# A pairwise-interaction tower on one core: the quads of one chunk dealt anew, 50 to 49

### Which function is being tuned?

```python
def reference(dense_ctx, ids, tbl_0, ..., tbl_39, W_top1, b_top1, W_top2, b_top2, W_top3, L0_rec_W):
    e = jnp.stack([tbl_0[ids[:, 0]], ..., tbl_39[ids[:, 39]]], axis=1)    # (2048, 40, 32), f32
    i, j = np.triu_indices(40, k=1)                                        # 780 pairs of fields
    z = jnp.einsum('bke,kef,bkf->bk', e[:, i, :], L0_rec_W, e[:, j, :])    # W: (780, 32, 32)
    h = jnp.concatenate([z, dense_ctx], axis=1)                            # (2048, 780 + 16)
    h = jnp.maximum(h @ W_top1 + b_top1, 0.0)                              # 512 columns
    h = jnp.maximum(h @ W_top2 + b_top2, 0.0)                              # 256 columns
    return h @ W_top3                                                      # 1 column
```

### What does the change do?

The first pair of groups keeps its two quads with three mixed tiles. Each of the other four pairs deals its 28 products to seven blocks with six mixed tiles (`WINS`), and an eighth place takes a block of group 3 against group 0, so that one quad of each chunk is gone: 49 instead of 50, 196 instead of 200 in all. The bank of sums is still filled seven times a chunk (the seventh now with one quad), and the MLP has the same steps. The quads of the pair of groups 2 and 3 move behind three quads of group 4. A mixed tile is copied in runs of neighbouring fields. Weights from quad 10 on and the MLP weights are loaded once certain quads are multiplied; the first ScalarE copies into mixed tiles, the subtraction `rest(2, 1)` and the waits of the first two quads for those copies change their order; gathers that were due after 11 look-up units wait for all 16. `zs` becomes a ring of 12 slots for 14, and `eT` has six mixed slots for three. Left out of the diff below are re-sized tiles, the matching indices and blank lines.

```diff
--- before.py
+++ after.py
@@ -32,18 +32,49 @@
 MIXES = ((0, 1, 1, 1), (0, 0, 0, 1), (1, 1, 0, 0))
+WINS = {1: {0: (1, 2, 3, 4), 2: (1, 3, 4, 5), 3: (1, 4, 5, 6), 4: (1, 5, 6, 7), 5: (0, 1, 6, 7), 6: (0, 1, 2, 7), 7: (0, 1, 2, 3)},
+        2: {0: (1, 2, 3, 4), 1: (2, 3, 4, 5), 3: (2, 4, 5, 6), 4: (2, 5, 6, 7), 5: (0, 2, 6, 7), 6: (0, 1, 2, 7), 7: (0, 1, 2, 3)},
+        3: {1: (0, 2, 3, 4), 2: (0, 3, 4, 5), 3: (0, 4, 5, 6), 4: (0, 5, 6, 7), 5: (0, 1, 6, 7), 6: (0, 1, 2, 7), 7: (0, 1, 2, 3)},
+        4: {0: (1, 2, 3, 4), 1: (2, 3, 4, 5), 2: (3, 4, 5, 6), 4: (3, 5, 6, 7), 5: (0, 3, 6, 7), 6: (0, 1, 3, 7), 7: (0, 1, 2, 3)}}
+WIN_TILES = {p: [fields for mover, fields in wins.items() if mover < 2 * Q - 1] for p, wins in WINS.items()}
+MIX_SLOTS = 2 * Q - 2
+
+
+def runs_of(fields):
+
+    runs = []
+    for slot, field in enumerate(fields):
+        if runs and field == runs[-1][1] + runs[-1][2] and field % Q:
+            runs[-1][2] += 1
+        else:
+            runs.append([slot, field, 1])
+    return runs
+
+
+def pair_quads(p):
+
+    c, g = 2 * p, 2 * p + 1
+    if p == 0:
+        mix = [("mix", p, k) for k in range(len(MIXES))]
+        return [[(0, g, ("group", c)), (1, g, mix[2]), (2, c, mix[1]), (3, c, mix[1])],
+                [(0, c, ("group", g)), (1, c, mix[0]), (3, g, ("group", g)), (2, g, mix[2])]]
+    blocks = [(mover % Q, c + mover // Q, ("mix", p, WIN_TILES[p].index(fields)) if mover < 2 * Q - 1 else ("group", c))
+              for mover, fields in WINS[p].items()]
+    loser = next(mover for mover in range(Q) if mover not in WINS[p])
+    return [[blocks[-1]] + blocks[Q - 1:-1], [(loser, 3, ("group", 0))] + blocks[:Q - 1]]
+
+
 def plan_quads():
     quads = []
     for p in range(GROUPS // 2):
         c, g = 2 * p, 2 * p + 1
-        mix = [("mix", p, k) for k in range(len(MIXES))]
-        both = [[(0, g, ("group", c)), (1, g, mix[2]), (2, c, mix[1]), (3, c, mix[1])],
-                [(0, c, ("group", g)), (1, c, mix[0]), (3, g, ("group", g)), (2, g, mix[2])]]
         of_c = [[(r, c, ("group", other)) for r in range(Q)] for other in range(c)]
-        of_g = [[(r, g, ("group", other)) for r in range(Q)] for other in range(c)]
-        quads += of_c + of_g[:2] + both + of_g[2:]
+        of_g = [[(r, g, ("group", other)) for r in range(Q)] for other in range(c) if (g, other) != (3, 0)]
+        early = 1 if p == 1 else Q
+        quads += of_c[:Q - 1] + (pair_quads(1) if p == 2 else []) + of_c[Q - 1:] + of_g[:early]
+        quads += (pair_quads(p) if p != 1 else []) + of_g[early:]
     return quads
@@ -51,6 +82,8 @@
     if tile[0] == "group":
         return [tile[1] * Q + q for q in range(Q)]
+    if tile[1] > 0:
+        return [2 * tile[1] * Q + field for field in WIN_TILES[tile[1]][tile[2]]]
     return [(2 * tile[1] + side) * Q + q for q, side in enumerate(MIXES[tile[2]])]
@@ -85,15 +118,18 @@
+COPIES = [2 * len(MIXES)] + [sum(len(runs_of(fields)) for fields in WIN_TILES[p]) for p in range(1, GROUPS // 2)]
 MIXED = [[n for n in range(QUADS) if mixed_of(n) == p] for p in range(GROUPS // 2)]
 ROW_SLOTS, ET_SLOTS, PROD_SLOTS, IDS_SLOTS = 4, 14, 3, 3
 PAIR_BANKS = 3
+Z_SLOTS = 12
 TRANSPOSE_AHEAD = 1
 LOADS = [(0, 3), (3, 10), (10, 21), (21, 36), (36, QUADS)]
+LOAD_AT, MLP_LOAD_AT = [0, 5, 15], 25
 LAYERS = [(KT, M1), (M1, M2), (M2, 1)]
@@ -135,6 +171,8 @@
             starts = list(range(0, len(tile) - (at == 0), 2))
         else:
             starts = [0] + list(range(len(tile) % 2 + 2, len(tile) - 1, 2))
+            if (t, at) == (CHUNKS - 2, M1 + 1):
+                starts = [0]
         made += [tile[a:b] for a, b in zip(starts, starts[1:] + [len(tile)])]
     return made
@@ -160,7 +198,7 @@
     for t in range(1, CHUNKS):
         steps = batches(t, [("mlp", t - 1) + step for step in MLP_STEPS])
         hots = [h for h, (t_, _) in enumerate(HOTS) if t_ == t + 1]
-        twos = range(t * QUADS + 1, (t + 1) * QUADS, 2)
+        twos = [cycle[0] for cycle in CYCLES if t * QUADS <= cycle[0] < (t + 1) * QUADS]
         blocks = []
@@ -183,8 +221,8 @@
-UNITS_FROM = 7
-EARLY_AT = (41, 41, 43, 45, 47)
+UNITS_FROM = 6
+EARLY_AT = (40, 40, 42, 44, 46)
 SIDES = plan_sides()
@@ -259,7 +298,7 @@
 MIXED_AT = {t * QUADS + first_quad(2 * p + 1) - (2 if p == 0 else 0): (t, p) for t in range(CHUNKS) for p in range(GROUPS // 2)
             if (t, p) != (0, 0)}
-FIRST_MIXES = [(0, 0, 0, 1), (0, 1, 0, 3), (0, 2, 2, 4), (1, 0, 1, 2), (1, 0, 2, 4), (1, 1, 3, 4), (1, 2, 0, 2)]
+FIRST_MIXES = [(0, 0, 0, 1), (0, 1, 0, 3), (0, 2, 2, 4), (1, 2, 0, 2), (1, 1, 3, 4), (1, 0, 1, 2), (1, 0, 2, 4)]
 assert all({q for side_, k_, a, b in FIRST_MIXES if (side_, k_) == (side, k) for q in range(a, b)} ==
            {q for q in range(Q) if MIXES[k][q] == side} for side in range(2) for k in range(len(MIXES)))
@@ -270,6 +309,7 @@
 TWO_WORK, STEP_WORK, UNIT_WORK, PRODUCT_WORK = 4.25, 0.86, 0.62, 1.15
 FIRST_AHEAD, LAST_AHEAD = 23, 6
+QUIET_FROM = 11
 def plan_work():
@@ -307,7 +347,8 @@
 def units_due(k, m):
-    return math.floor(2 * UNITS * (1 + GATHERS_DUE[k * GATHERS + m] / (FIRST_AHEAD - 5)))
+    used = math.floor(2 * UNITS * (1 + GATHERS_DUE[k * GATHERS + m] / (FIRST_AHEAD - 5)))
+    return used if used <= QUIET_FROM else 2 * UNITS
 def wait(engine, semaphore, count):
@@ -457,11 +498,16 @@
                 t_, p_ = divmod(t * len(MIXED) + p - 1, len(MIXED))
                 wait(sp, multiplied, 2 * (t_ * QUADS + MIXED[p_][-1] + 1))
-                for k, sides in enumerate(MIXES):
+                for k, sides in enumerate(MIXES if p == 0 else []):
                     for side in range(2):
                         part = slice(EMB * sides.index(side), EMB * (sides.index(side) + sides.count(side)))
                         sp.dma_start(eT[part, ET_SLOTS + k, :],
                                      eT[part, slot_of(t, 2 * p + side), :]).then_inc(mixed, 16)
+                for k, fields in enumerate(WIN_TILES[p] if p > 0 else []):
+                    for slot, field, count in runs_of(fields):
+                        row = EMB * (field % Q)
+                        sp.dma_start(eT[EMB * slot:EMB * (slot + count), ET_SLOTS + k, :],
+                                     eT[row:row + EMB * count, slot_of(t, 2 * p + field // Q), :]).then_inc(mixed, 16)
             def load_table(g):
                 sp.dma_start(raw_parts[g], hot_table[:, g]).then_inc(hot_table_loaded[g], 16)
@@ -478,12 +524,17 @@
             load_table(3)
             load_weights(1, 2)
             load_ids(3)
-            load_weights(2, len(LOADS))
             load_ids(4)
-            for dst, src in ((w1s, w1), (w2s, w2), (w3s, w3), (b1s, b1), (b2s, b2)):
-                sp.dma_start(dst[:], src).then_inc(mlp_loaded, 16)
             load_dense(0)
             for at in range(TOTAL):
+                for k, late in enumerate(LOAD_AT):
+                    if late == at:
+                        sp.wait_ge(multiplied, 2 * at + 1)
+                        load_weights(2 + k, 3 + k)
+                if at == MLP_LOAD_AT:
+                    sp.wait_ge(multiplied, 2 * at + 1)
+                    for dst, src in ((w1s, w1), (w2s, w2), (w3s, w3), (b1s, b1), (b2s, b2)):
+                        sp.dma_start(dst[:], src).then_inc(mlp_loaded, 16)
                 for h in IDS_AT.get(at, []):
                     load_ids(h)
                 if at in MIXED_AT:
@@ -527,7 +578,7 @@
                     act.wait_ge(remainder, len(SPLITS))
                 act.wait_ge(reduced, t * QUADS + min((kt + 1) * PER_KT, QUADS))
-                act.activation(zs[:, t % 2, kt, :], zps[:, :], ACT.Copy).then_inc(z_drained, 1)
+                act.activation(zs[:, (t * KT + kt) % Z_SLOTS, :], zps[:, :], ACT.Copy).then_inc(z_drained, 1)
             def drain_mlp(t, banks, layer, m):
                 out_tile = mlp_out(layer, m)
@@ -598,8 +649,8 @@
             drain_hot(0)
             mix_first(0)
             drain_hot(1)
+            mix_first(1)
             round_part(2, 1)
-            mix_first(1)
             round_part(3, 0)
             act.wait_ge(codes_turned, 1)
             act.wait_ge(consts_built, 2 + Q)
@@ -681,7 +732,6 @@
             rest(2, 0)
             for u in range(FIRST_UNITS):
                 make_unit(2, u)
-            rest(2, 1)
             done = 0
             for at in range(TOTAL):
@@ -694,19 +744,21 @@
                 groups_there(dve, t, n)
                 if mixed_of(n) is not None:
-                    if at < 2:
-                        dve.wait_ge(mixed_first, len(FIRST_MIXES))
-                    else:
-                        dve.wait_ge(mixed, 16 * 2 * len(MIXES) * (t * len(MIXED) + mixed_of(n)))
+                    if at >= 2:
+                        dve.wait_ge(mixed, 16 * (t * sum(COPIES) + sum(COPIES[:mixed_of(n) + 1]) - COPIES[0]))
                 for half in range(2):
                     a, b = [slot_of(t, tile[1]) if tile[0] == "group" else ET_SLOTS + tile[2]
```

(23 more changed lines are left out.)

### Where does the old version spend its time?

How to read it: one execution, slowest core, us unless ns; L and a number is a source line. 1 busy time by engine, 2 the same in 40 slices (tenths; PEclk the granted TensorE clock), 3 DMA queues, 4 the chain that set the end, 5 groups by cost and what they waited for, 6 DMA issues and landing times.

```text
span 666.8 us, 11818 instructions
## 1 busy us (share of the span) xinstructions
PE 646.2 (97%) x5120; PEld 203.1 (30%) x5120; DVE 539.1 (81%) x517; ACT 271.5 (41%) x199; POOL 373.0 (56%) x391
## 2 busy tenths in 40 slices
PE   3889999999999999999999999999999999999998
PEld 1332223332233333333223332323222223222233
DVE  5898999999888878888878888888877888878810
ACT  3656778776555555451073737381010000000002
POOL 5776667765556666566556665656556555550000
PEclk9999999999999999999999999999999999999999
DMA  8923303033213012103121202002211202001000
GB/s 283 344 81 91 93 13 92 14 81 88 50 34 90 12 43 59 44 11 102 46 60 38 63 13 58 13 11 59 59 35 36 57 12 60 11 11 48 0 1 0
DMA packets 26227, 38.61 MB, mean 58 GB/s; under 512 B 9072, under 2 KB 15360, under 8 KB 26048
## 3 DMA queue, kind: packets, MB, share of 16 engines
q1 hardware_dynamic: 13856, 31.54, 14.6%
q0 software_dynamic: 12288, 6.32, 6.2%
q10 hardware_dynamic: 32, 0.01, 0.0%
HBM read 22.88 MB, written 0.01 MB: 34 GB/s over the span
## 4 chain that ended last, share of the span: by engine, by line
PE 94%; DMA 1%; DVE 1%; ACT 1%; SPq 1%; issue 1%; DVEq 0%; ACTq 0%
PE tps L729 33%; PE zps L751 28%; PE mlp_ps L802 16%; PE mlp_ps L782 13%; PE tps L802 4%; DMA zs<-in_hot_table 1%; DVE prods L707 1%; DMA eT<-eT 1%; ACT eT L579 0%; PE zps L738 0%; SPq L463 0%; ACT parts L553 0%; ACT eT L572 0%; DVE zs L642 0%; PE mlp_ps L807 0%
## 5 line engine op out<-in xcount | busy, mean ns | idle before, releaser
L707 DVE TENSOR_TENSOR prods<-tps,eT 128x1024 f32<-128x1024 f32 x400 | 468.6, 1216 | 88.8 <-PE tps L729 84.3
L514 POOL DMA_INDIRECT rows<-in_table,idx x384 | 372.3, 970 | 223.5 <-DVE prods L707 144.4
L729 PE MATMUL tps<-eT,weights 32*128 32x512 f32 x1600 | 238.6, 640 | 2.8 <-ACT eT L579 2.2
L751 PE MATMUL zps<-prods,select 128*32 128x512 f32 x1600 | 201.0, 601 | 1.0 <-DVE prods L707 0.5
L782 PE MATMUL mlp_ps<-hot,parts 128*32 128x512 bf16 x1536 | 101.6, 389 | 13.9 <-DVE hot L650 11.1
L564 ACT ACTIVATE hot<-hot,ones 128x2048 bf16<-128x2048 bf16 x55 | 110.1, 2002 | 1.8
L729 PEld LDWEIGHTS tps<-eT,weights 32*128 32x128 f32 x1600 | 69.3, 182 | 135.0 <-DVE prods L707 86.7
L561 ACT ACTIVATE hot<-ids,minus_code 128x2048 bf16<-128x2048 int16 x55 | 109.4, 1990 | 0.0
L802 PE MATMUL mlp_ps<-zs,w1s 128*128 128x512 f32 x182 | 89.9, 617 | 0.0
L751 PEld LDWEIGHTS zps<-prods,select 128*32 128x32 f32 x1600 | 37.6, 108 | 145.6 <-issue 80.6
L530 ACT ACTIVATE zs<-zps 128x512 f32<-128x512 f32 x28 | 16.7, 597 | 151.3 <-PE zps L751 151.3
(11 more groups left out here) (29 smaller groups left out, 49.0 us busy)
## 6 DMA issues: line engine op xcount, KB each, us to landing
ids<-in_hot_ids SPq DMA_DIRECT2D x16, 512.0 KB, 4.2
eT<-eT SPq DMA_DIRECT2D x38, 192.0 KB
rows<-in_table,idx POOLq DMA_INDIRECT x384
eT<-eT SPq DMA_DIRECT2D x38, 128.0 KB
eT<-eT SPq DMA_DIRECT2D x38, 64.0 KB
zs<-in_hot_table SPq DMA_DIRECT2D x4, 512.0 KB, 8.6
w1s<-in_w SPq DMA_DIRECT2D x1, 1792.0 KB
weights<-in_wt SPq DMA_DIRECT2D x1, 960.0 KB
```

The lines of the kernel that those rows point to most:

```text
L514: pool.indirect_dma_start(rows[:, k % ROW_SLOTS, m * EMB:(m + 1) * EMB], None, table, bass.IndirectOffsetOnAxis(ap=idx[:, g, t, m:m + 1], ...
L707: dve.tensor_tensor(prods[:, at % PROD_SLOTS, 2 * half:2 * half + 2, :], tps[:, (2 * at + half) % PAIR_BANKS, :, :], tiles, ALU.mult).then ...
L729: last = pe.matmul(tps[:, (2 * at + half) % PAIR_BANKS, bank, :], weights[part, n, :], eT[part, slot_of(t, g), :], start=True, stop=True)
L751: last = pe.matmul(zps[EMB * r:EMB * (r + 1), :], select[:, off:off + EMB], prods[:, at % PROD_SLOTS, bank, :], start=kt < KT - 1 and slot ...
```

### How long did it take before?

| what | before |
| --- | --- |
| time, median of 3 (lowest to highest) | 665.78 us (665.53 to 667.64) |
| profiled execution: its time, its span | 668.57 us, 666.8 us |
| TensorE (PE) busy | 646.2 us, 97% |
| VectorE (DVE) busy | 539.1 us, 81% |
| ScalarE (ACT) busy | 271.5 us, 41% |
| GpSimd (POOL) busy | 373.0 us, 56% |
| chain of waits that ended last | PE 94% |
| from 60 to 100 us: PE and DVE busy | 39.10 and 37.69 us of 40.00 |
| from 490 to 638 us: PE and DVE busy | 147.54 and 120.50 us of 148.00 |
| the two ScalarE passes of a one-hot unit | 1990 and 2002 ns |
| granted TensorE clock | 1.00 (0.99 from 640 us on) |

### What happened to the run time?

Slower: a run takes 0.78% more time than it did.

The changed kernel takes 671.61 us (median of 8, 670.95 to 672.73) for 666.14 us before (median of 8, 665.53 to 667.74); the ratio is 1.0078, with an interval of 1.0066 to 1.0089. It is slower, though it does 16 blocks less. The profiled execution of after took 673.82 us and its span is 672.0 us; the mean granted clock was 0.995 there, and 0.995 or 0.997 in every execution after, for 1.000 in the profiled execution before. Both profiled executions are longer than their medians, by 2.2 us after and 2.4 us before.

A forecast was written before the change was run, and what follows sets the result against it. TensorE was taken to bound the kernel almost everywhere (97% busy), with VectorE nearly as full only in chunk 0. The sum was 665.8 - 8.4 (quads) - 2.5 (start) + 9.4 (drains) = 664.3 us, range 659 to 669.5.

The forecast's parts named there:

- A quad costs TensorE 2.0 us, and in chunk 0 it costs VectorE 2.4 us; 8.4 us in all.: One quad fewer per chunk: TensorE saves 2.0 us in each of three chunks, VectorE 2.4 us in chunk 0; 8.4 us.
- Eleven drains are exposed at 0.85 us each, 9.4 us.: Chunks 1 and 3, cycles with MLP steps: 5 and 6 new TensorE waits for the bank's drain, 9.4 us back.
- The start gains 2.5 us, because two waits of VectorE for mixing copies go.: At the start, VectorE's two 1.5 us waits for copies into mixed tiles mostly go; an estimated 2.5 us gain.
- The extra mixing copies land in time.: Some 13 copies a pair of groups, where there were six, should land within the five quads ahead of their use.
- The forecast's strongest argument for a slower kernel: Chunk 1: drains queue behind 2 us one-hot passes, mixed tiles come late; about 670 us; chance of slower 0.2.

### Why was the prediction wrong?

The forecast was 664.3 us, 659 to 669.5, with faster the likeliest; the kernel took 671.61 us, 5.5 us more than before and 7.3 us more than forecast. The main cause of its being slower is one that the forecast named: with 49 quads a chunk, the sum bank fills at an odd count in chunks 1 and 3, so that TensorE stands for ScalarE's drain between two adjacent reduces, in eleven cycles. Counting the pairs of quads anew in each chunk, with the early MLP steps of the last chunk moved one quad to fit, took the kernel from 671.61 to 662.70 us. What the forecast had wrong is the start, counted as a gain of 2.5 us, where the later rounding of the third table, and the subtraction behind it, cost 2.7 us; and it put at nothing the one-hot units that were packed in twos, which cost 2.0 us. Without these two costs the kernel took 658.25 us instead of 662.70.

- "A quad costs TensorE 2.0 us, and in chunk 0 it costs VectorE 2.4 us; 8.4 us in all." The direction was right and the size near. With all three costs taken out the kernel is 7.8 us faster than before. The profiled executions agree: from the first to the last drain of the sum bank they take 565.91 us and, before, 573.61 us, 7.7 us less or 1.9 us a quad. Everything else that differs in that stretch is in this number too. Such stretches repeat closely where the code is the same: from the first drain to the sixth, 108.70, 108.71, 108.71 and 108.71 us in four kernels.
- "Eleven drains are exposed at 0.85 us each, 9.4 us." Right: 8.9 us by the kernel without them, 0.93 us by the single cycle (6.84 for 5.91 us). TensorE had no slack to lose there, as it was busy 147.54 of 148.00 us in that stretch before. A run that only moved the first reduce ahead of the MLP steps gave back 4.5 us and might have been read as the whole price. But it made VectorE stand 1.62 us a cycle and the next transform wait for a free bank.
- "The start gains 2.5 us, because two waits of VectorE for mixing copies go." This step failed. Both waits went and the first multiply did start 2.1 us earlier, but the first drain came at 63.78 us, for 62.88 before. The forecast followed the engine that had been waiting and not the work pushed behind it: the rounding of the third table, now behind four copies on ScalarE, feeds the third group's look-ups. TensorE stood 2.14 and 0.86 us, and its granted clock, which had been at full rate, was 0.50 from 32 to 34 us and 0.66 in the two after. With the rounding back ahead of the copies, and the subtraction that needs it ahead of the first multiply, the clock stayed at 1.00 there, the first drain came at 60.70 us, and the kernel took 668.90 us. Of the forecast's gain, the stretch from the drain of the second looked-up bank to the first drain of the sum bank showed 1.4 us with that old order (35.38 for 36.81 us), but none is left in the whole time: the 7.8 us are used up by the 7.7 us that came behind the first drain. What lies ahead of that stretch varies by 2.6 us (its start lies at 23.86 to 26.44 us in the eight profiled executions), so where it went is open. The Trainium skill, in "TensorE: Matmul & The Clock Gate", section "HAM oscillation — how this bites in real kernels", says that a gap in which TensorE idles can put it back to its lower clock, so that the work behind the gap starts slow. The trace agrees as far as two stands with four short matmuls between them are such a gap: behind them 40 look-up matmuls took 3.96 us, which took 2.34 us before.
- "The extra mixing copies land in time." Right: by the list of transfers in the profile they are 234 instead of 114, and VectorE waits for none of them.
- No term at all stood for the look-ups' start moving from quad 7 to quad 6. It was in the diff as one number, and by the kernel's plan it puts two one-hot units of ScalarE, 8 us, into every second cycle of chunk 0. In one of these they ran ahead of the drain of the looked-up bank, and TensorE stood 1.33 us for that drain at 116.4 us. Spread over two cycles, with the look-ups still from quad 6 on, the kernel took 669.63 us, 2.0 us less, and the stretch from the first to the sixth drain fell from 108.70 to 107.04 us. The forecast's strongest argument for a slower kernel had named this very mechanism, a drain queued behind one-hot units, but put it into chunk 1 and priced it with mixed tiles that come late. The Trainium skill states in "PSUM — Partial Sum Buffer", section "Engine vs sequencer instructions", that ScalarE's queue is strictly first in, first out. The trace agrees: the bank was drained at 115.76 us, directly behind the second unit, with no idle time between.

The measured times give 666.1 - 7.8 (four quads, and what the rest of the start gives) + 8.9 (drains) + 4.4 (the late rounding and the packed units) = 671.6 us. Since these terms are the differences between four kernels, they must add up. A sum that need not is that of the stretch from the first to the last drain, in the profiled executions: 573.6 - 7.7 (quads) + 8.6 (drains) + 1.7 (units, 107.04 for 108.70 us) + 1.6 (second fall of the clock) = 577.8 us, for 577.97 measured.

What stays open is why the clock fell a second time, to 0.61 at 336 to 340 us, in the profiled execution of the changed kernel. It fell right behind a stand of 0.72 us for the drain at the end of chunk 1, which the kernels with only the old start or only the spread units have as well, without the fall. With the first reduce moved ahead of the MLP steps the stand there is 1.1 us: the clock stayed at 1.00 in the kernel with that edit alone, and was 0.67 from 328 to 332 us in the one that has the other two edits besides. The traces do not show in how many other executions it fell, so a part of what each edit gave back against the changed kernel can be this; in the profiled execution the fall cost 1.6 us (28.43 us for 26.79 in the stretch that contains it).

### What carries over to other kernels?

- Where work is paired or unrolled by two and a buffer fills every eight steps, the parity of the total decides where the fill falls. Removing one step can move every later hand-over from a place where it hides to one where it is exposed. Check the phase of each periodic hand-over, not only the amount of work.
- When an operation is moved ahead on an in-order engine, follow what it pushes back, up to the first reader of that result.
- An experiment that hides a wait by moving work can bring a wait of its own. Look at the period of the cycle before taking its gain for the price of the wait.

### What did the runs show of the hardware?

- Handing the bank from TensorE to ScalarE and back cost more than the drain itself: the drain lasts 0.60 us, and the cycle that contained it grew by 0.93 us (6.84 for 5.91 us).
- Two stands of TensorE, of 2.14 and 0.86 us (busy 1.05 of 4 us), were followed by a granted clock of 0.50 and 0.66 over the next 4 us; with the third table rounded early again it was busy 3.69 of those 4 us and the clock stayed at 1.00. The profiled executions of all four kernels with the late rounding show such a fall there, and none of the three with the early one, nor the kernel before. Stands of 0.72 us, one every 24 us in chunk 3, left it at 1.00, but behind one at 334.6 us it fell to 0.61, and why is open.
- Doubling the mixing copies, from 114 to 234 DMAs (all transfers together from 38.61 to 51.01 MB), made no engine wait for them in the changed kernel, and VectorE for 0.7 us at most in the variants of it.
